# Moving the work at three seams of a projection-and-attention kernel

**Profile.** One profiled execution on the slowest core, in us unless ns is written; L12 is line 12 of the kernel. 1 busy time (PEld: TensorE's weight loads), 2 busy tenths in 40 slices (PEclk: granted clock), 3 DMA queues, 4 the chain that ended last, 5 costly groups with the idle time before them and its releaser, 6 DMA issues.

```text
span 975.7 us, 18995 instructions
## 1 busy us (share of the span) xinstructions
PE 889.5 (91%) x6976; PEld 456.4 (47%) x6976; DVE 726.2 (74%) x1398; ACT 492.7 (51%) x1053; POOL 485.1 (50%) x531
## 2 busy tenths in 40 slices
PE   1668999999989896999999999999999999999864
PEld 0254555466534453445444444454445444544431
DVE  7999879976431656777787787777876877778775
ACT  6874438556312565455455455554554555545520
POOL 3172336476534344465455564654545546545641
PEclk9788999999989997999999999999999999999978
DMA  9944675666665977978888987878899889887952
GB/s 337 389 141 119 193 209 154 191 197 185 198 164 159 196 139 174 177 154 163 162 132 163 164 158 153 156 158 166 128 173 158 157 153 158 155 169 134 172 114 65
DMA packets 370939, 165.50 MB, mean 170 GB/s; under 512 B 324640, under 2 KB 353056, under 8 KB 370848
## 3 DMA queue, kind: packets, MB, share of 16 engines
q1 hardware_dynamic: 370848, 164.30, 77.2%
HBM read 50.87 MB, written 33.69 MB: 87 GB/s over the span
## 4 chain that ended last, share of the span: by engine, by line
PE 50%; DVE 9%; DMA 4%; ACT 3%; POOL 3%; issue 2%; SPq 1%; ACTq 0%; DVEq 0%
PE pj L282 40%; PE pj L1605 4%; PE sc L1584 2%; DVE negmax L1277 2%; DVE sc L1275 1%; DMA xt<-x_dram 1%; ACT pr L1462 1%; PE ops L282 1%; PE ops L1594 1%; POOL wt L1131 1%; PE ops L1596 1%; PE ops L1595 1%; DMA xs<-x_dram 1%; POOL qs L1131 1%; DVE quant L1236 1%
## 5 line engine op out<-in xcount | busy, mean ns | idle before, releaser
L282 PE MATMUL pj<-wt,xt 128*128 128x512 f16 x1440 | 328.1, 384 | 14.2 <-DMA xt<-xs 10.6
L1131 POOL TENSOR_TENSOR wt<-pr,wt 128x512 f16<-128x512 f32 x128 | 152.6, 1193 | 211.8 <-ACT wt L1466 211.8
L1462 ACT ACTIVATE pr<-sc,negmax 128x128 f32<-128x128 f32 x512 | 146.2, 368 | 218.0 <-DVE negmax L1279 217.7
L282 PEld LDWEIGHTS pj<-wt,xt 128*128 128x128 f16 x1440 | 139.0, 99 | 178.1 <-issue 18.1
L282 PE MATMUL pj<-wt,xs 128*128 128x512 f16 x768 | 174.9, 381 | 3.3 <-DVE qr L1257 2.0
L282 PE MATMUL pj<-wt,ot 128*128 128x512 f16 x768 | 175.7, 383 | 0.1
L1131 POOL TENSOR_TENSOR qs<-qr,qs 128x512 f16<-128x512 f32 x64 | 88.5, 1382 | 73.9 <-ACT qs L1455 69.3
L282 PEld LDWEIGHTS pj<-wt,xs 128*128 128x128 f16 x768 | 72.6, 98 | 87.4 <-issue 3.6
L282 PEld LDWEIGHTS pj<-wt,ot 128*128 128x128 f16 x768 | 73.1, 98 | 85.4 <-issue 3.5
L1275 DVE TENSOR_TENSOR sc<-sc,cst 128x512 f32<-128x512 f32 x128 | 87.9, 687 | 7.0 <-PE sc L1584 6.6
L1277 DVE TENSOR_REDUCE negmax<-sc 128x4 f32<-128x512 f32 x128 | 88.5, 691 | 4.4
(11 more groups left out here) (174 smaller groups left out, 1355.0 us busy)
## 6 DMA issues: line engine op xcount, KB each, us to landing
kl<-k_dram SPq DMA_DIRECT2D x22, 512.0 KB, 4.5
k_dram<-kst SPq DMA_DIRECT2D x32, 256.0 KB, 2.9
x_dram<-xs SPq DMA_DIRECT2D x15, 512.0 KB, 3.0
vh_dram<-vh SPq DMA_DIRECT2D x16, 264.0 KB, 2.7
vh<-vh_dram SPq DMA_DIRECT2D x32, 132.0 KB, 2.6
wt<-in_L_attn_wv SPq DMA_DIRECT2D x8, 512.0 KB, 7.0
wt<-in_L_attn_wk SPq DMA_DIRECT2D x8, 512.0 KB, 16.0
wt<-in_L_attn_wq SPq DMA_DIRECT2D x8, 512.0 KB, 9.6
```

The source lines that it names most:

```text
L282: last = pe.matmul(bank, a(k), wt[:, m, k, hf, part], start=(k, n) == (0, 0), stop=(k, n) == (NA - 1, 2))
L1131: pool.tensor_tensor(out_, full, high, ALU.subtract).then_inc(done, 1)
L1462: last = act.activation(pr[:, g % 2, j], sc[:, w % 4, j], ACT.Exp, bias=negmax[:, w, j:j + 1])
```

**Old kernel.**

| what | value |
| --- | --- |
| time, median of 3 runs | 977.02 us (975.55 to 977.40) |
| profiled execution, its own time | 977.71 us |
| its span | 975.7 us |
| TensorE matmuls busy | 889.5 us (91%) |
| VectorE busy | 726.2 us (74%) |
| ScalarE busy | 492.7 us (51%) |
| GpSimd busy | 485.1 us (50%) |
| granted TensorE clock, mean | 0.965 of full speed |

**Task.**

```python
dtA = A * dt[:, None]
V = jnp.exp(dtA[:, :, None] * ell)
K = 2.0 * jnp.einsum('chn,hnl->chl', Cc, V).real        # h, (16, 128, 1024)

xq = (x @ wq.T).reshape(B, T, n_heads, hd)              # 32 heads of 32; wk and wv alike
xq, xk = rotary_pos_emb(xq), rotary_pos_emb(xk)
scores = jnp.where(causal, einsum('bqhd,bkhd->bhqk', xq, xk) * scale, NEG_INF)
out = (softmax(scores) @ xv) @ wo.T

h = h + attention(_layernorm(h), wq, wk, wv, wo)
h = h + ffn_int8(_layernorm(h), qweight_t, wscale, bias)
```

**Modification.** The edits stand in four places.

- GpSimd, first part: at q = 1 chunk 0's root stands ahead of the last of three weight lows; at the end chunk 13's root stands ahead of weight lows 22 and 23, and chunk 14's root is in the first part.
- VectorE, first part: chunk 13's statistics and norm stand inside step q = 15, and chunk 14's statistics at the end of the part. Chunk 14's split halves lie in `osp` instead of `xs`.
- TensorE: chunk 13's values run by blocks of contraction rows (first four k of both output halves, then the last four), and the keys of batch 1, half 0, stand whole ahead of the scores of batch 0, half 1.
- Output weights: tiles 2 to 5 are loaded ahead of where they were, 6 and 7 one slot sooner, and VectorE makes the lows of tiles 4 to 7 one wave later than it did.

```diff
@@ -250,7 +250,7 @@
             act.wait_ge(x_rdy, n + 1)
             if n == 0:
                 act.wait_ge(abs_rdy, 2 * NA)
-            elif n != LAST_ROWS:
+            elif n < NEXT_LAST:
                 act.wait_ge(x_stored, 16 * n)
                 for half in rows_turned:
                     act.wait_ge(half, 16 * n)
@@ -498,11 +498,22 @@
                                            ALU.subtract).then_inc(tile_low, 1)
 
                 lows(FIRST_HALVES)
-                for q in range(NCH + 1):
-                    if q >= 3:
+                for q in range(NCH - 1):
+                    if q >= 4:
                         inverse_root(pool, q - 3, 0)
                         rows_low(pool, q - 3, rows_of(q - 3), xs_rows)
-                    lows(HALVES_AT.get(q, ()))
+                    lows(HALVES_AT.get(q, ())[:2 if q == 1 else None])
+                    if q == 1:
+                        inverse_root(pool, 0, 0)
+                        lows(HALVES_AT[q][2:])
+                        rows_low(pool, 0, rows_of(0), xs_rows)
+                inverse_root(pool, NCH - 4, 0)
+                rows_low(pool, NCH - 4, rows_of(NCH - 4), xs_rows)
+                inverse_root(pool, NCH - 3, 0)
+                lows(HALVES_AT[NCH - 1][0:1])
+                rows_low(pool, NCH - 3, rows_of(NCH - 3), xs_rows)
+                lows(HALVES_AT[NCH - 1][1:2])
+                inverse_root(pool, NEXT_LAST, 0)
 
             @block.vector
             def _(dve):
@@ -692,12 +703,14 @@
                             step_tables(p + 1)
                         if q % CP == 2:
                             block_tables(p + 1)
+                    if q == NCH - 1:
+                        rows_statistics(dve, NCH - 3, rows_of(NCH - 3))
+                        rows_normed(dve, NCH - 3, rows_of(NCH - 3))
                     if q >= 4:
                         values_low(dve, q - 4, 1)
                     if q in SCALED_AT:
                         scale(SCALED_AT[q])
-                rows_statistics(dve, NCH - 3, rows_of(NCH - 3))
-                rows_normed(dve, NCH - 3, rows_of(NCH - 3))
+                rows_statistics(dve, NEXT_LAST, rows_of(NEXT_LAST))
                 values_low(dve, NCH - 4, 0)
 
             @block.scalar
@@ -915,6 +928,7 @@
             return score_bank(2 + hf) if b == LAST - 1 else pj[:, 1 - hf]
 
         xts = [xs_rows.rearrange("p (f r k t) -> p f r k t", f=2, r=2, t=P), xt[:]]
+        next_halves = osp[:].rearrange("p a r n -> p (a r n)")
         last_rows, last_halves = o[:].rearrange("p h d -> p (h d)"), qs[:].rearrange("p a r n -> p (a r n)")
 
         w8_words = [t[:].bitcast(I32).rearrange("p (k c) -> p k c", c=L // 4) for t in (hb, tmp)]
@@ -1023,8 +1037,9 @@
             turn_rows(sp, NCH - 3, xt[:], xs_rows, range(1, 2))
             load_rows(sp, LAST_ROWS, last_rows)
             store_values(sp, NCH - 4)
-            turn_rows(sp, NEXT_LAST, ot[:], xs_rows)
-            store_rows(sp, NEXT_LAST, xs_rows)
+            sp.wait_ge(rows_turned[1], 16 * (NCH - 2))
+            turn_rows(sp, NEXT_LAST, ot[:], next_halves)
+            store_rows(sp, NEXT_LAST, next_halves)
             store_values(sp, NCH - 3)
             turn_rows(sp, LAST_ROWS, xt[:], last_halves)
             store_rows(sp, LAST_ROWS, last_halves)
@@ -1039,16 +1054,16 @@
             normed_turned(1)
             for hf in range(2):
                 load_values(0, hf)
+            load_out(W_OUT[2:4])
             for w in range(2):
                 probabilities_turned(0, w)
             queries_turned(0, 1)
             probabilities_turned(0, 2)
-            load_out(W_OUT[2:3])
             probabilities_turned(0, 3)
             keys_turned(0, 1)
             normed_turned(2)
             queries_turned(1, 0)
-            load_out(W_OUT[3:4])
+            load_out(W_OUT[4:5])
             for w in range(4, 6):
                 probabilities_turned(0, w)
             keys_turned(1, 0)
@@ -1056,7 +1071,7 @@
                 probabilities_turned(0, w)
             queries_turned(1, 1)
             load_values(1, 0)
-            load_out(W_OUT[4:5])
+            load_out(W_OUT[5:6])
             outputs_turned(0, 0)
 
             for i in range(1, LAST):
@@ -1064,8 +1079,8 @@
                     if w == 0:
                         keys_turned(i, 1)
                     probabilities_turned(i, w)
-                    if i == 1 and w < 3:
-                        load_out(W_OUT[5 + w:6 + w])
+                    if i == 1 and w < 2:
+                        load_out(W_OUT[6 + w:7 + w])
                     if i == 1 and w == 3:
                         load_residual(0)
                     if w == 1:
@@ -1148,8 +1163,7 @@
                 for k in ks:
                     pool.tensor_copy(wf[:, k], w8_words[k // 4][:, k % 4].bitcast(I8)).then_inc(w8_rdy, 1)
 
-            inverse_root(pool, NEXT_LAST, 0)
-            rows_low(pool, NEXT_LAST, kl[:], xs_rows)
+            rows_low(pool, NEXT_LAST, kl[:], next_halves)
             inverse_root(pool, LAST_ROWS, 0)
             rows_low(pool, LAST_ROWS, last_rows, last_halves)
             weights8(range(4))
@@ -1315,7 +1329,7 @@
                                              scalar=wscl[:, O:O + 1], in1=wt[:, O, j % NA, :, 0],
                                              op0=ALU.mult, op1=ALU.subtract).then_inc(out_low, 1)
 
-            rows_statistics(dve, NEXT_LAST, kl[:])
+            rows_normed(dve, NEXT_LAST, kl[:])
             values_low(dve, NCH - 4, 1)
             for n, (m, sc_) in enumerate(((Q, HD ** -0.5 / X_SCALE), (K, 1.0 / X_SCALE))):
                 for r, t in enumerate((cosine, sine)):
@@ -1324,7 +1338,6 @@
             dve.tensor_scalar(coef[:, 4:5], unscale[:, V:V + 1], unscale[:, O:O + 1], 1.0 / V_SHIFT,
                               ALU.mult, ALU.mult).then_inc(coef_rdy, 1)
             dve.wait_ge(coef_rdy, 5)
-            rows_normed(dve, NEXT_LAST, kl[:])
             rows_statistics(dve, LAST_ROWS, last_rows)
             values_low(dve, NCH - 3, 0)
             rows_normed(dve, LAST_ROWS, last_rows)
@@ -1382,8 +1395,8 @@
                         keys_rotated(i + 1, 0)
                     if w == 3:
                         queries_rotated(i + 1, 1)
-                    if i == 1 and w < 4:
-                        out_lows(W_OUT[4 + w:5 + w])
+                    if i == 1 and 0 < w < 5:
+                        out_lows(W_OUT[3 + w:4 + w])
                     if w == 4 and i >= 2:
                         ffn_out(i - 2, 1)
             residual(LAST - 2, 1)
@@ -1478,8 +1491,8 @@
                     act.activation(wt[:, O, j % NA, :, 0], out_staged(j).rearrange("p (f n) -> p f n", f=2), ACT.Copy,
                                    scale=wscl[:, O:O + 1]).then_inc(out_high, 1)
 
+            rows_high(act, NEXT_LAST, kl[:], next_halves)
             values_high(act, NCH - 4, 1)
-            rows_high(act, NEXT_LAST, kl[:], xs_rows)
             for hf in range(2):
                 values_high(act, NCH - 3, hf)
             rows_high(act, LAST_ROWS, last_rows, last_halves)
@@ -1608,8 +1621,7 @@
 
             oview = ops[:].rearrange("p b k t -> p b (k t)")
 
-            for hf in range(2):
-                values(pe, NCH - 3, xt, hf)
+            values_in_parts(pe, NCH - 3, xt)
             for hf in range(2):
                 values(pe, NEXT_LAST, ot, hf)
             first, second = range(4), range(4, NA)
@@ -1630,9 +1642,8 @@
             pe.wait_ge(v_low, 2 * NCH)
             weigh(0, 0)
             pe.wait_ge(k_rot, 2)
-            keys(1, 0, first)
+            keys(1, 0)
             scores(0, 1)
-            keys(1, 0, second)
             weigh(0, 1)
             pe.wait_ge(q_rot, 3)
             queries(1, 1)
```

**Predicted.** TensorE was taken to bound the kernel, save at four seams where it starves. The gains 1.1 + 3.0 + 2.4 + 2.5 + 7.5 = 16.5 us were to reach the end: 960.5 us, range 955 to 969.

**After the run.** New time over old: 0.9898, so faster.

| | before | after |
| --- | --- | --- |
| time, median | 977.21 us (975.55 to 978.52, 4 executions) | 966.08 us (963.74 to 968.80, 4 executions) |
| span of the profiled execution | 975.7 us | 964.2 us |
| TensorE matmuls busy | 889.5 us | 881.8 us |
| granted TensorE clock, mean | 0.965 | 0.977 |

The ratio after to before is 0.9898, with a 95% interval of 0.9873 to 0.9923: the kernel is about 1% faster (0.8 to 1.3%). The medians differ by 11.1 us, the spans of the profiled executions by 11.5 us. 960.5 us was forecast, from 955 to 969.

The account below looks back on a forecast made before the run.

Parts of the forecast that it names:

- the four places: The four seams where TensorE was said to starve: chunk 0, chunk 13, batch 0's second-half scores, and batch 1.
- Chunk 0: Root ahead of GpSimd's third weight low brings VectorE's norm, the transposes and step 4 about 1.1 us sooner.
- Chunk 13: TensorE's 3.62 us idle for its transpose shrinks by 3.0 us, with 0.6 us kept for barrier and value banks.
- The clock term: Behind chunk 13's idle, the next 96 matmuls lose 2.9 us to a slower clock; 2.4 us counted as gain.
- Scores of batch 0: Half 1: twelve matmuls of the keys fill TensorE's 3.13 us idle; the softmax follows only in part: 2.5 us.
- Batch 1: With output-weight loads a slot or more ahead, the softmax runs at TensorE's pace, ending waits for tile 4's high: 7.5 us.
- Over 1 us: In batch 1, the lows made a wave later may hold the projection by over 1 us.
- the rival that would have made the kernel slower: Output-weight loads delay batch 0's probability transposes 5 us, tile 7's late low holds the projection: 980 us; slower 0.03.

**Why the direction was right and the gain a third smaller than forecast.**

The kernel became faster because the softmax of batch 1 no longer makes VectorE and ScalarE take turns, and because TensorE idles 1.6 us less around chunk 13 and keeps its full clock behind that. The output-weight edits alone (loads sooner, lows a wave later) took the kernel before from 976.81 to 970.92 us, 5.9 us; the edits on chunks 13 and 14 alone took it to 972.37 us, 4.4 us. The two make 10.3 us of the 11.1. The forecast had the direction right, three of the four places, and that the gains add up; its sum was 16.5 us. Term by term:

- **Chunk 0, 1.1 us forecast, nothing measured.** The step said that a root ahead of the third weight low brings the norm, the transposes and step 4 forward. Chunk 0's values started at 76.69 us instead of 76.55. The norm did start 1.7 us sooner, but it took 2.59 us beside the displaced low, against 0.81 alone. With the low moved off the norm as well, the norm took 0.81 us, an angle product beside the low took 2.34 us instead of 0.41, and the values started at 76.58, released by VectorE's weight scale. In the kernel before that scale was ready at 76.10 us, so earlier transposes alone could have won under 0.5 us. The step took for a wait on GpSimd what was a full list on VectorE, and a low cost that list 1.5 to 1.9 us in each of the three places where it was tried. The Trainium skill (SBUF — State Buffer, Who interferes with whom) says that VectorE and GpSimd contend for a shared pair of ports when VectorE's instruction is in a two-port mode, or has two inputs in SBUF while GpSimd's reads SBUF, and that the pair is an exclusive lock: the later of the two waits. The trace agrees: in each of the three places VectorE's operation had started 0.1 to 0.6 us after the low, and it ended 0.3 to 0.6 us after it.
- **Chunk 13, 3.0 us of idle and 2.4 us of clock forecast; 1.6 and 2.6 us, together 4.2, in the profiled pair, 4.4 us when the part ran alone.** The mechanism was right and the idle was mis-sized: of 3.6 us, 2.0 stayed. 0.6 us were kept for barrier and value banks; it was 1.62 at the barrier plus 0.38 behind the first twelve matmuls. Chunk 13's norm also ran beside a weight low (2.60 us); the store of chunk 11's values waited for the vector step behind that norm, the load of chunk 14 stood behind the store in the DMA queue and was issued 1.8 us later than before (260.90 against 259.13), and its root, now ahead of the barrier, ended last. With the low moved away the idle at the barrier was 0.60 us, so the barrier alone takes what was kept for barrier and banks. The clock term is not one number: in three kernels that shared the old code here, with the same idle of 3.6 us, the 96 matmuls behind it took 23.5, 22.1 and 22.2 us, that is 1.4 to 2.7 us over the 20.7 of full rate, from start to start. (The forecast's 2.9 us set 23.62 us, measured to the end of the last matmul, against 20.72 from start to start; on like terms it is 2.7.) The profile before is the one with the 2.7, so the match of 2.6 with the 2.4 that was forecast is partly luck.
- **Scores of batch 0, 2.5 us forecast; 2.7 us in the profiled pair, 1.4 us when run alone (0 to 2.5).** The match of the pair is partly luck. In two kernels with the old order and a warm clock the stretch from batch 0's queries to batch 1's first scores took 52.7 us, in the changed kernel 52.1; in the profile before it was 54.8, since the clock had fallen there (granted 0.90 from 338 to 355 us, 1.00 in the changed kernel). So at full clock the order is worth 0.6 us here. It does fill the idle ahead of the scores, 0.19 us instead of 3.13, but it moves an idle stretch of 1.7 us behind batch 1's queries, a wait for VectorE's normalised outputs; there the clock fell in the kernel with this edit alone (twelve matmuls in 4.40 us instead of 2.75).
- **Batch 1, 7.5 us forecast; 5.2 us in the profiled pair, 5.9 us when run alone.** Two steps failed. The first is the cause: VectorE's wait of 5.82 us was put down to a load, and that was 2.8 us of it. With the loads early but the lows back in their old waves, VectorE still waited 3.02, 2.24 and 2.76 us, the second scores waited 8.02 us, the stretch to batch 2's first scores took 45.9 us, and the kernel 969.69 us; with the lows late but the loads back, the stretch took 42.4 us and the kernel 967.68 us; with both it was 41.8 us. So the lateness of the lows, which the forecast counted as a cost, brings the larger part, some 4 us. The loads bring 0.7 us in the stretch; by the whole times they are not told from nothing. The second is the size of the cost of late lows. "Over 1 us" for the projection's wait was 2.91 us, and the clock fell behind it: 21 matmuls in 6.39 us instead of 4.69. Up to batch 1's second scores 8.5 us were won; behind them 3.3 us were lost. The wait was 2.91 us in each of the three profiled kernels that had both early loads and late lows.

That the gain reaches the end was right: 12.0 us ahead at batch 2, 11.5 at the end of the span. Of the rival that would have made the kernel slower, the delay of batch 0's probabilities behind a megabyte of weights did not reach TensorE (its first weighting started 32.0 us after batch 0's first queries in both kernels, with no wait for it); the hold of the projection by tile 7's low did, at the size above.

The Trainium skill (TensorE: Matmul & The Clock Gate, What's actually happening) says that the clock gate has two states, 1.2 and 2.4 GHz, set by how busy the array has been. That agrees with matmuls of 128x512 that take 0.37 us behind idle time (4.40 us for twelve, between the full rate and half of it) and 0.216 us in a steady stretch (10.36 us for 48).

**What to carry to other kernels.**

When one engine waits for another in each turn of a loop, read both engines' orders before blaming the transfer that feeds them: here the first needed what stood behind the second's long item, and the second needed what stood behind the first's wait, and putting one consumer a turn later paid more than loading its data sooner. Work moved on GpSimd can be charged to what VectorE does beside it, so look at which operation it will fall on, and ask whether VectorE's list or the wait sets the time. Take no clock term from one profile: behind the same idle stretch the loss was 1.4 us in two profiles and 2.7 in a third.

**What the runs showed of the hardware.**

- A norm of 128x1024 fp32 from SBUF took 0.81 us alone and 2.59 to 2.60 us beside GpSimd's 2.1 us subtraction. The profile shows this as a longer VectorE instruction, not as idle time.
- Which of the two is charged, and whether either is, depends on the operation and on who starts first. The kernel before shows the two other cases: a VectorE product with one input in PSUM runs beside a low in its usual 1.21 us, and GpSimd's split of rows, started 0.12 us after a VectorE product of two SBUF inputs, takes 3.09 us, against 2.12 where VectorE stands idle.

```profile
61.86 1.21 DVE L520 TENSOR_TENSOR wt<-ps_t,xq 128x1024 f32<-128x1024 f32 x1
...
87.55 1.21 DVE L520 TENSOR_TENSOR wf<-wf 128x1024 f32<-128x1024 f32 x1
...
87.67 3.09 POOL L262 TENSOR_TENSOR xs<-kl,xs 128x1024 f16<-128x1024 f32 x1 [6.28 <-ACT xs L257]
...
262.85 2.12 POOL L262 TENSOR_TENSOR xs<-kl,xs 128x1024 f16<-128x1024 f32 x1 [2.02 <-ACT xs L257]
```

- TensorE's clock fell behind the same short idle stretch in some profiles and not in others. 1.7 us of idle time ahead of the last weighting before batch 1's keys are in the profiles of the five kernels with the new order of the keys. In three of them the next twelve matmuls took 4.40 or 4.44 us, in two 2.75. TensorE's timeline of the changed kernel has

```profile
341.96 0.18 PE L1607 MATMUL ops<-vh,wt 128*128 128x33 f16 x1 [1.71 <-DVE o L1303]
...
342.27 2.75 PE L282 MATMUL pj<-wt,xt 128*128 128x512 f16 x12
```

and that of the kernel with no low beside the norms

```profile
341.63 0.18 PE L1606 MATMUL ops<-vh,wt 128*128 128x33 f16 x1 [1.71 <-DVE o L1302]
...
341.93 4.44 PE L282 MATMUL pj<-wt,xt 128*128 128x512 f16 x12
```

Two single profiles can differ by some 1.7 us through this alone. The kernels differ elsewhere, so what decides it is open.
